# Products into a free PSUM bank ahead of six waits of TensorE

### What is the reference?

```python
def _attention(x, w_qkv, w_out, b_out):
    qkv = x @ w_qkv
    q, k, v = jnp.split(qkv, 3, axis=-1)
    ...
    q = _rotary(q)
    k = _rotary(k)
    attn = jax.nn.softmax(jnp.einsum('bhid,bhjd->bhij', q, k) * scale, axis=-1)
    out = jnp.einsum('bhij,bhjd->bhid', attn, v)
    ...
    return out @ w_out + b_out
...
for i in range(DEPTH):
    xs = _layernorm(xs, ln_s_g[i], ln_s_b[i])
    x_s = _attention(xs, w_qkv_s[i], w_out_s[i], b_out_s[i]).reshape(b, t, p, d)
    ...
    xt = _layernorm(xt, ln_t_g[i], ln_t_b[i])
    x_t = _attention(xt, w_qkv_t[i], w_out_t[i], b_out_t[i])
    ...
    x = _layernorm(x_s + x_t, ln_f_g[i], ln_f_b[i]) + x
```

### Which lines change?

A helper `idle_work` issues n fp32 products of the identity with itself, 128x128 by 128x512, into a given PSUM bank. Nothing reads what they write. They are issued in every layer ahead of the wait of six steps, once the bank is free: 3 before the turn of the first spatial half (not for the first turn of the program), 2 before the first head of the second spatial half and of the first temporal half, and 3 before the first mix of the first spatial half and of both temporal halves. That is 61 products over the program.

```diff
--- before.py
+++ after.py
@@ -188,6 +188,9 @@
 STEPS = numbered()
 PLAN = list(STEPS.values())
 BRANCH = {S: SPATIAL, T: TEMPORAL}
+FILL_MIX = {(S, 0, 0): 3, (T, 0, 0): 3, (T, 1, 0): 3}
+FILL_TURN = {(S, 0): 3}
+FILL_HEAD = {(S, 1, 0): 2, (T, 0, 0): 2}
 
 
 def metaformer(nc, x, w_s, w_t, vec_in, rope_s, rope_t, headmask, ident_in, pairmask,
@@ -572,6 +575,12 @@
                     last = nc.tensor.transpose(turn[:, u % 2, j * P:(j + 1) * P], src, ident[:, :])
                 last.then_inc(turn_full, 1)
 
+            def idle_work(bank, n):
+
+                for _ in range(n):
+                    nc.tensor.matmul(bank.rearrange("p (c n) -> p c n", n=P), ident[:, :],
+                                     ident[:, None, :].broadcast_to([P, BANK // P, P]), start=True, stop=True)
+
             def small_bank(u):
                 if u >= 2:
                     wait_read(pe, small_free, u - 2)
@@ -583,6 +592,9 @@
                 n = br.block if br else 0
                 if q.step == "turn":
                     normal = STEPS["normal", q.layer, q.kind, q.half, 0]
+                    if q.turns >= 2:
+                        wait_read(pe, turn_free, q.turns - 2)
+                        idle_work(turn[:, q.turns % 2, :], FILL_TURN.get((q.kind, q.half), 0))
                     for t in range(2):
 
                         pe.wait_ge(nrm_ready, 2 * normal.nth + t + 1)
@@ -652,6 +664,8 @@
                         last.then_inc(score_full, 1)
                 elif q.step == "head":
                     i = STEPS["score", q.layer, q.kind, q.half, q.group].scores
+                    wait_read(pe, turn_free, q.turns - 2)
+                    idle_work(turn[:, q.turns % 2, :], FILL_HEAD.get((q.kind, q.half, q.group), 0))
                     pe.wait_ge(prob_ready, 2 * i + 1)
                     for z in range(2):
                         turned([prob[:, i % 2, g, k, :] for k in (2 * z, 2 * z + 1) for g in (0, 1)], q.turns + z)
@@ -684,6 +698,7 @@
 
                     wait_read(pe, small_free, values.smalls)
                     wait_read(pe, small_free, values.smalls + 1)
+                    idle_work(small_bank(q.smalls), FILL_MIX.get((q.kind, q.half, q.group), 0))
                     ahead = range(2 * per_unit)
                     for k in ahead:
                         weighted(k, 0)
```

### What did one profiled run look like?

One profiled execution on the slowest core, in us unless ns is written; L12 is line 12 of the kernel. 1 busy time (PEld: TensorE's weight loads), 2 busy tenths in 40 slices (PEclk: granted clock), 3 DMA queues, 4 the chain that ended last, 5 costly groups with the idle time before them and its releaser, 6 DMA issues.

```text
span 800.3 us, 20269 instructions
## 1 busy us (share of the span) xinstructions
PE 538.9 (67%) x8482; PEld 408.6 (51%) x8482; DVE 552.2 (69%) x1484; ACT 285.8 (36%) x436; POOL 250.7 (31%) x197
## 2 busy tenths in 40 slices
PE   1586866667768556676957666686665349779993
PEld 0373754356456344554744455365444336557773
DVE  6789667869985796799578859966783265324543
ACT  0435533353274144335525244463231113213330
POOL 5415023231330334025033321502314312663442
PEclk9889678688978877898679788978865568979997
DMA  3000047000000000000000000000000300113303
GB/s 106 1 2 2 2 143 251 3 2 15 1 2 11 19 2 2 15 1 2 3 27 3 2 15 2 2 2 2 1 2 32 101 1 18 41 44 108 106 31 99
DMA packets 17132, 24.51 MB, mean 31 GB/s; under 512 B 2546, under 2 KB 11892, under 8 KB 16980
## 3 DMA queue, kind: packets, MB, share of 16 engines
q1 hardware_dynamic: 14548, 18.04, 7.2%
q0 software_dynamic: 2496, 5.18, 1.8%
HBM read 16.99 MB, written 9.33 MB: 33 GB/s over the span
## 4 chain that ended last, share of the span: by engine, by line
DVE 32%; issue 31%; PE 22%; POOL 7%; ACT 4%; another core or an unknown queue 2%; DMA 1%; SPq 0%; POOLq 0%; DVEq 0%; ACTq 0%
DVE rope L903 5%; DVE rope L893 5%; DVE x_nrm L857 5%; PE small L787 5%; PE score L769 5%; POOL rstd L410 4%; PE turn L572 3%; DVE stats L809 3%; PE score L779 2%; PE score L623 2%; PE small L678 2%; DVE rope L904 2%; POOL x_bias L440 1%; DVE x_res L874 1%
## 5 line engine op out<-in xcount | busy, mean ns | idle before, releaser
L410 POOL TENSOR_TENSOR rstd<-veps,mhalf 128x8 f32<-128x8 f32 x28 | 46.5, 1659 | 304.7 <-DVE veps L832 304.7
L522 ACT ACTIVATE probT<-turn 128x512 f32<-128x512 f32 x96 | 54.2, 595 | 94.1 <-PE turn L572 93.3
L572 PE MATMUL turn<-ident,prob 128*128 128x128 f32 x384 | 70.6, 344 | 17.7 <-ACT prob L516 17.7
L421 POOL TENSOR_TENSOR kR<-rope,rope 128x512 f32<-128x512 f32 x32 | 43.9, 1371 | 118.1 <-DVE rope L893 118.1
L922 DVE TENSOR_REDUCE top<-score 128x16 f32<-128x1024 f32 (+1 forms) x48 | 58.5, 1218 | 32.2 <-PE score L648 32.1
L648 PE MATMUL score<-kE,qT 32*32 32x64 f32 (+1 forms) x3072 | 62.4, 273 | 21.7 <-issue 10.4
L516 ACT ACTIVATE prob<-prob 128x1024 f32<-128x1024 f32 x48 | 49.7, 1053 | 68.7 <-DVE prob L924 68.7
L678 PE MATMUL small<-v_t,probT 128*32 128x68 f32 x1024 | 35.5, 285 | 55.5 <-DVE o_nrm L939 21.2
L648 PEld LDWEIGHTS score<-kE,qT 32*32 32x32 f32 (+1 forms) x3072 | 53.0, 130 | 33.7 <-issue 24.5
L1048 DVE COPY hT<-score 128x512 f32<-128x512 f32 x46 | 31.7, 690 | 55.2 <-PE score L779 45.0
L572 PEld LDWEIGHTS turn<-ident,prob 128*128 128x128 f32 x384 | 57.0, 178 | 21.7 <-ACT prob L516 19.1
(11 more groups left out here) (116 smaller groups left out, 1097.1 us busy)
## 6 DMA issues: line engine op xcount, KB each, us to landing
w_all<-in_w SPq DMA_DIRECT2D x2, 2048.0 KB, 20.6
dispatched<-in_slots_init SPq DMA_DIRECT2D x2, 1518.0 KB, 10.2
slots<-dispatched SPq DMA_DIRECT2D x6, 396.0 KB, 3.9
pairs<-answers SPq DMA_DIRECT2D x8, 256.0 KB, 3.7
ws<-in_w_s SPq DMA_DIRECT2D x4, 257.0 KB, 2.7
wt<-in_w_t SPq DMA_DIRECT2D x4, 257.0 KB, 2.7
x_in<-in_x SPq DMA_DIRECT2D x2, 512.0 KB, 4.7
vec<-in_vec_in SPq DMA_DIRECT2D x4, 256.0 KB, 3.9
```

Source lines behind the costliest of these rows:

```text
L410: nc.gpsimd.tensor_tensor(rstd[:, q.nth % 4, :], veps[:, q.nth % 4, :], mhalf[:, :], ALU.pow).then_inc(rstd_ready, 1)
L421: nc.gpsimd.tensor_tensor(kR[:, tile % 2, :], rope1[:, (2 * tile) % 4, :], rope2[:, (2 * tile) % 4, :], ALU.add).then_inc(rope_sum, 1)
L522: nc.scalar.activation(probT[:, q.nth % 2, 2 * k:2 * k + 2, 2 * h:2 * h + 2, :].rearrange("p k g n -> p k (g n)"), turn[:, u % 2, :].rearr ...
L572: last = nc.tensor.transpose(turn[:, u % 2, j * P:(j + 1) * P], src, ident[:, :])
```

### What were the times without the change?

| | before |
|---|---|
| median of 3 runs | 801.78 us (801.6 to 801.96) |
| profiled execution | 802.05 us, span 800.3 us |
| granted TensorE clock, mean | 0.806 of full |
| TensorE matmul busy | 538.9 us, 67% of the span |
| VectorE busy | 552.2 us, 69% |
| ScalarE busy | 285.8 us, 36% |
| GpSimd busy | 250.7 us, 31% |
| chain that ended last | VectorE 32%, issue 31%, TensorE 22%, GpSimd 7% |

### Did it help?

The edit cost 0.83% of the run time.

The changed kernel takes 809.19 us (803.73 to 810.2, 11 runs) against 801.49 us (796.64 to 802.76, 11 runs) for the kernel before: a ratio of 1.0083, 95% interval 1.0056 to 1.0109. It is slower. Its executions fall in two groups: five took 803.7 to 806.4 us at a mean granted clock of 0.849 to 0.861, and six took 809.2 to 810.2 us at 0.841 to 0.849. The median stands in the upper group, and so the quotient of the medians, 1.0096, is above the ratio; differences between kernels are safer read from the ratios.

A forecast was written before the change was run, and what follows sets the result against it. Slow TensorE work behind waits was taken to set the end where the change acts, VectorE elsewhere. Some 6.5 us a layer, 26 us in four, cut to 17 us off 801.8, gave 784 us, range 771 to 797 us.

The forecast's parts named there:

- the two other places give about 0.5 us each: Ahead of the first spatial mix and the second half's temporal mix: a gain of about 0.5 us each per layer.
- The prediction's way to the slower side: Fills begun after the clock fell take 1.8 us each, outlasting two or three waits a layer by 2 us; slower 0.09.
- VectorE starts some 1.6 us sooner: Ahead of the second spatial half's first head: transposes fall from 1.97 to about 1.05 us, first scores gain about 0.6.
- The following mix and head then gain about 1.5 us more: Behind the first scores of the second spatial half: mix and head gain about 1.5 us more per layer.
- The temporal project: Ahead of the temporal project: 64 mix products of 2.06 us and the transposes gain about 1.5 us a layer.
- The next spatial project: Ahead of it: four products fall from 5.30 towards 3.67 us, of which the first product's 1 us counts.
- What was taken off for risk: Of 26 us in four layers two thirds were taken, 17 us, as several fills start late or at the low clock.

### Why was the prediction wrong?

It said 784 us, with 771 to 797 as the range, and the kernel became 0.8% slower, 809.19 against 801.49 us.

The fills, the products of the identity that the change adds, raised the mean granted clock from 0.806 to 0.839, and more was lost than won.

**The main cause: fills that outlast their wait.** The three products ahead of the second half's temporal mix can start only when ScalarE has copied the values out of the `small` bank, 3.09 us into a wait of some 5 us. They run mostly at the low clock (0.58 of full granted over the 6 us around them), take 5.06 us in place of 2.81, and the mix starts 3.2 us late; the faster mix and transposes behind them give 1.4 us back. The direct cost in the trace is 1.7, 1.8, 1.8 and 1.0 us in the four layers, 6.3 us in all. With those four fills left out the kernel took 798.14 us, ratio to before 0.998; cut from three products to one it took 792.15 us, ratio 0.9888. With no fill but these the kernel took 804.17 us, ratio 1.0043; in its first layer the three products happened to run at the high clock, took 2.81 us and won 1.2 us.

**The step that failed first: "the two other places give about 0.5 us each".** The second half's temporal mix was one of the two, and it cost 1.0 to 1.8 us a layer. The prediction took the length of the idle time for the room of the fill. The room is from the moment the bank is free to the moment the wait would end, here 1.8 us of the 5. The prediction's way to the slower side did describe it, at 1.8 us a product and 2 us late in two or three places a layer; it happened in one place a layer. That its "near 810 us" came within 1 us of the measured time is in part luck: as much again was lost at the temporal scores, which it didn't name. The other of the two places, ahead of the first spatial mix, gave 0.6 to 0.7 us a layer in three layers. But in the first layer the mix of the kernel before had followed the scores without a wait, and the fill cost 3.4 us. The price was read from one layer in the middle and multiplied by four; with this fill left out as well as the four, the kernel took 3.5 us less, 794.67 us.

**The head of the second spatial half: right in its first half, wrong in the second.** "VectorE starts some 1.6 us sooner": it gained 1.1 to 1.4 us. "The following mix and head then gain about 1.5 us more": VectorE fell back by 1.1 to 2.0 us a layer instead, 6.4 us in all, as much as at the late fills. TensorE, now faster, reached the transposed probabilities before ScalarE had them: ScalarE was still at four key copies (2.55 us in all) and an exponential (1.04 us), and copied the probabilities only then. So a wait of 2.00 us arose where there had been none, and in three layers the clock fell behind it. Not all of the loss is the clock's: in the first layer it held, and TensorE stopped for 1.49 us ahead of the last two temporal scores, for nothing that the profile shows, where the kernel before had its stop behind them. With this fill alone the kernel took 803.09 us against 802.63, no gain; with it taken out of the whole change, 805.27 us, ratio 1.0014 against 1.0083 with it.

**The temporal project: mis-sized.** 1.5 us a layer were forecast, 0.1 to 0.4 measured. Two fills shortened the wait from 4.94 to 2.56 us, and still the 64 mix products behind it took 1.78 us (2.06 before) and the eight transposes 1.97 us as before. A shorter wait was not short enough.

**The next spatial project: right.** 1 us a layer was forecast, and 0.9 to 1.0 came; with the head's fill alone, and so without this one, VectorE gained nothing there in the two middle layers. The fill there ran partly at the low clock, 4.38 us, but had room for it, as the project waits for VectorE anyway: its wait was 1.36 us (1.28 before), and its four products took 3.67 us in place of 5.30.

**What was taken off for risk.** A third of the sum was taken off for fills that start late. That treats a late fill as one that wins nothing. A late fill takes away: 6.3 us for the four and 3.4 us for the very first, so that of the 11.2 us won at all other places 1.5 were left, and the temporal scores took those and 5 more.

The Trainium skill, "TensorE: Matmul & The Clock Gate", section "What's actually happening", says that where the clock changes depends on the phase of a free-running observation, and so varies between runs of one kernel. The traces agree as far as they go: behind the same wait, of 1.96 to 2.00 us and at the same instruction, the eight transposes took 1.97 us in three layers and 1.09 us in the first layer with the head's fill alone, and 1.09 us in all four with the one-product fill. The Trainium skill, "TensorE: Matmul & The Clock Gate", section "HAM oscillation — how this bites in real kernels", tells of a kernel in which each wait for data drops the clock and the next piece starts at the low one; here that is seen ahead of the second half's temporal mix, where the fill behind 3.09 us of idle time took 5.06 us, but not at every wait, as the 2.81 us behind 2.40 us of idle time show.

What stays open: leaving out the late fill moved the median by 11 us, and by the ratios 8.3 us, while its direct cost is 6.3 us in the trace, and alone it cost 3.2 us. The two traces differ by 9.0 us at the last division: 5.5 us stand at this mix, 5.6 us at the temporal scores, and other places take 2.1 us back. The temporal scores ran at the low clock in three layers of the changed kernel and in one of the kernel without the fill. That a given fall is caused by the fill far ahead of it, and isn't a matter of where the phase happens to stand, was not shown; the executions of the changed kernel, one and the same program, differ by 6.5 us (803.73 to 810.2), and the shorter ones have the higher granted clock (0.849 to 0.861 against 0.841 to 0.849). Each kernel's places are read from one trace, and that of the kernel without the late fill is of its second shortest execution (795.21 us).

### What carries over to other kernels?

Products that only keep TensorE's clock up are free only inside the stretch from the moment their bank is free to the moment the wait would have ended; size them for the low clock unless they start at the high one, and when in doubt take one and not three (0.9888 against 1.0083 here, from one place). Read that room in every instance of the place, the first layer too. And follow a faster engine to its next wait: a gain that ends in a new wait of 2 us can lose the clock there and be given back in full.

### What had not been expected of the hardware

- With the head's fill alone the clock fell right behind a wait of 2.00 us (1.00 of full granted from 219 to 235 us, 0.50 from 237.6 us on), though TensorE had been busy for 8.5 of the 10 us ahead of that wait; in another layer it held through a wait of the same length.
- A wait cut from 4.94 to 2.56 us still had the low clock behind it, in all four layers (64 mix products took 1.78 to 1.91 us; at the high clock, in the second half, 1.34).
- A single product of 1.56 to 2.03 us, put 3 us into a wait of 5 us, was worth 0.5 to 0.7 us at that place in three layers of four.
- Three products put 2.40 us into that wait ran at the high clock (2.81 us) in one layer, and 2.20 us into it at the low one (5.46 us) in the next, in one execution of one kernel.
- TensorE stopped for 1.0 to 1.8 us in or right behind the temporal scores, for nothing that the profile shows, in every layer that ran their first 128 products at the high clock; in the seven layers, over all traces, that ran them at the low one (2.04 us) it didn't. So all 256 products took about as long at the high clock with a stop inside (4.7 to 5.8 us) as at the low one without (5.0 to 5.6 us).
